# Gated cross-attention and expert layer: head 4's loads moved, first group term by term, score bias and row maximum in one instruction

**Trace summary.** One profiled execution on the slowest core, in us unless ns is written; L12 is line 12 of the kernel. 1 busy time (PEld: TensorE's weight loads), 2 busy tenths in 40 slices (PEclk: granted clock), 3 DMA queues, 4 the chain that ended last, 5 costly groups with the idle time before them and its releaser, 6 DMA issues.

```text
span 849.7 us, 12541 instructions
## 1 busy us (share of the span) xinstructions
PE 831.7 (98%) x4338; PEld 702.4 (83%) x4338; DVE 454.9 (54%) x786; ACT 427.2 (50%) x1043; POOL 419.7 (49%) x301
## 2 busy tenths in 40 slices
PE   8999999999999999999999889999999999999997
PEld 6788888888888888888888778888888888888876
DVE  6965553424433594434334656765565556454674
ACT  5654443535445464434433746766656555644332
POOL 0186537162533536261612546665555555652465
PEclk9999999999999999999999979999999999999999
DMA  6455864636363535626257787756556555631001
GB/s 222 150 197 160 302 204 149 226 122 214 137 222 134 189 114 190 218 105 225 90 200 261 257 266 249 241 193 203 181 187 200 193 181 185 216 120 38 2 37 63
DMA packets 93183, 149.62 MB, mean 176 GB/s; under 512 B 7360, under 2 KB 44352, under 8 KB 93120
## 3 DMA queue, kind: packets, MB, share of 16 engines
q1 hardware_dynamic: 93120, 148.81, 51.8%
HBM read 96.36 MB, written 52.43 MB: 175 GB/s over the span
## 4 chain that ended last, share of the span: by engine, by line
PE 89%; DVE 4%; DMA 2%; ACT 2%; issue 1%; POOL 1%; SPq 0%; POOLq 0%; ACTq 0%
PE chain L1272 10%; PE chain L1274 10%; PE chain L1273 10%; PE extra L1272 8%; PE extra L1274 8%; PE extra L1273 8%; PE extra L1424 6%; PE extra L1430 6%; PE extra L1427 6%; PE chain L1385 6%; PE chain L1410 6%; PE extra L1397 3%; DMA qT<-q_scr 1%; ACT probs L760 1%; DMA t_raw<-in_ctx 1%
## 5 line engine op out<-in xcount | busy, mean ns | idle before, releaser
L523 POOL TENSOR_TENSOR w_lo<-w_raw,w_hi 128x1024 fp32r<-128x1024 f32 x33 | 81.9, 2481 | 199.1 <-ACT w_hi L649 199.1
L760 ACT ACTIVATE probs<-probs,neg_max 128x128 f32<-128x128 f32 x256 | 99.3, 390 | 42.7 <-DVE neg_max L1097 42.7
L1424 PE MATMUL extra<-wo_hi,attn_hi 128*128 128x512 f32 x240 | 105.1, 438 | 0.2 <-DVE acc L1127 0.2
L551 POOL TENSOR_TENSOR full_bias<-mask_bias,pos_bias 128x1024 f32<-128x1024 f32 x32 | 76.4, 2388 | 54.4 <-DVE probs L1090 36.8
L559 POOL TENSOR_TENSOR probs<-probs,prob_scale 128x512 f32<-128x512 f32 x64 | 66.7, 1042 | 72.0 <-DVE prob_scale L1106 71.6
L1430 PE MATMUL extra<-wo_hi,attn_lo 128*128 128x512 f32 x240 | 101.8, 424 | 0.0
L1427 PE MATMUL extra<-wo_lo,attn_hi 128*128 128x512 f32 x240 | 101.5, 423 | 0.0
L1272 PE MATMUL chain<-t_hi,w_hi 128*128 128x512 f32 x256 | 100.0, 391 | 0.0
L1274 PE MATMUL chain<-t_hi,w_lo 128*128 128x512 f32 x256 | 99.6, 389 | 0.0
L1273 PE MATMUL chain<-t_lo,w_hi 128*128 128x512 f32 x256 | 99.6, 389 | 0.0
L649 ACT ACTIVATE w_hi<-w_raw 128x1024 fp32r<-128x1024 f32 x59 | 62.2, 1055 | 68.9 <-PE extra L1274 56.5
(11 more groups left out here) (161 smaller groups left out, 1847.0 us busy)
## 6 DMA issues: line engine op xcount, KB each, us to landing
kT<-k_scr SPq DMA_DIRECT2D x32, 512.0 KB, 3.8
qT<-q_scr SPq DMA_DIRECT2D x32, 512.0 KB, 4.8
v<-v_scr SPq DMA_DIRECT2D x32, 512.0 KB, 4.4
v_scr<-dve_out SPq DMA_DIRECT2D x48, 256.0 KB, 4.2
k_scr<-dve_out SPq DMA_DIRECT2D x48, 256.0 KB, 2.1
q_scr<-dve_out SPq DMA_DIRECT2D x48, 256.0 KB, 2.0
w_raw<-in_w_k SPq DMA_DIRECT2D x16, 512.0 KB, 4.7
w_raw<-in_w_q SPq DMA_DIRECT2D x16, 512.0 KB, 4.5
```

Source lines behind the costliest of these rows:

```text
L523: pool.tensor_tensor(w_lo[i][:, :], w_from[i][:, :], w_hi[i][:, :].bitcast(F32), ALU.subtract).then_inc(w_lo_made[i], 1)
L551: pool.tensor_tensor(full_bias[:, :, :], mask_bias[:, :, :], pos_bias[p][:, :].unsqueeze(1).broadcast_to([P, B, P]), ALU.add).then_inc(bia ...
L760: ins = act.activation(probs[p][:, b, :], probs[p][:, b, :], ACT.Exp, bias=neg_max[:, p, b:b + 1], scale=1.0, accum_out=sums[:, p, b:b + 1])
L1424: pe.matmul(bank, ah[:, at], wh, start=first, stop=False, skip_group_check=True)
```

**Timings so far.**

| what | value |
|---|---|
| time, median of 3 runs | 850.97 us (850.04 to 851.58) |
| the profiled execution's own time | 851.46 us |
| its span, first to last instruction | 849.7 us |
| mean granted TensorE clock | 0.994 of full speed |
| TensorE busy | 831.7 us (98%), 4338 matmuls |
| VectorE, ScalarE, GpSimd busy | 454.9, 427.2, 419.7 us |
| HBM read, written | 96.36 MB, 52.43 MB |
| bias addition to scores (L1090, VectorE) | 64 times, mean 685 ns |
| row maximum (L1097, VectorE) | 64 times, mean 686 ns |
| exponential (L760, ScalarE) | 256 times, mean 390 ns |

**Task.**

```python
a = ln(x)                                             # (8, 128, 512)
q = (rms(a) * ln_weight) @ w_q.T                      # 32 heads of 128
k, v = ctx @ w_k.T, ctx @ w_v.T
score = einsum('bqhd,bkhd->bhqk', q, k) + position_bias[None]
score = where(mask, score, -inf)
p = where(mask, softmax(score), 0)
attn = einsum('bhqk,bkhd->bqhd', p, v)
x = x + tanh(g_xattn) * (a + attn @ w_out.T)
y = ln(x)
base = y @ W_base.T + b_base
route = top-2 of softmax(y @ W_gate.T), renormalised, over 8 experts of rank 16
x = x + tanh(g_ffn) * (base + ((y @ A.T) * route) @ B)
```

**Change tried.** It has three parts. The loads of head 4's k and q are issued right behind those of v of head 2, and the four loads of the accumulator (`load_acc`), of which three stood there, go to the loops of heads 0, 1 and 2; ScalarE's ring of store buffers grows from two to four, one for each place. In group 0 the products P2 to P3 run term by term over all four places, each term behind the wait for its own operand, and VectorE makes all four `c11` blocks before the low parts of P5. The bias addition and the row maximum become one instruction for each 128x128 block, which computes (score with its sign turned) + (bias with its sign turned) and the minimum of the row; the sign is turned in `x_scale`, and the exponential runs with scale -1.

```diff
# SyncE
...
                         load_kq(3)
                         load_v(2)
-                        load_acc(0)
-                        load_acc(2)
-                        load_acc(1)
+                        load_kq(4)
...
                 if h == 0:
+                    load_acc(0)
+                if h == 1:
+                    load_acc(1)
+                if h == 2:
+                    load_acc(2)
                     load_acc(3)
...
-                if h + 4 < H:
+                if 0 < h and h + 4 < H:
                     load_kq(h + 4)
# ScalarE
-                if uses > 0:
-                    act.wait_ge(act_stored[i], 16 * uses)
-                act.activation(act_out[i][:, :], chain[t][:, :], ACT.Copy, scale=-1.0).then_inc(c21_made, 1)
+                if g > 0:
+                    act.wait_ge(act_stored[t], 16 * g)
+                act.activation(act_out[t][:, :], chain[t][:, :], ACT.Copy, scale=-1.0).then_inc(c21_made, 1)
...
-                act.wait_ge(max_made, 2 * h + half + 1)
+                act.wait_ge(scores_biased, 2 * h + half + 1)
...
-                                         scale=1.0, accum_out=sums[:, p, b:b + 1])
+                                         scale=-1.0, accum_out=sums[:, p, b:b + 1])
# GpSimd: full_bias
-                                   ALU.add).then_inc(bias_made, 1)
+                                   ALU.subtract).then_inc(bias_made, 1)
# VectorE
-                    dve.tensor_scalar(mask_bias[:, :, :], mask8[:, :, :], -MASKED, MASKED,
+                    dve.tensor_scalar(mask_bias[:, :, :], mask8[:, :, :], MASKED, -MASKED,
                                       ALU.mult, ALU.add).then_inc(mask_made, 1)
...
             token_sum(0, 0)
-            make_c11(0, 0)
-            make_c11(0, 1)
+            for t in range(PLACES):
+                make_c11(0, t)
             make_w_lo(0, S_P5)
...
             token_sum(0, 1)
-            make_c11(0, 2)
-            make_c11(0, 3)
...
-                        dve.tensor_tensor(x_scale[:, :], rstd[:, :], rms_inv[:, :], ALU.mult).then_inc(ln_chain, 1)
+                        dve.scalar_tensor_tensor(out=x_scale[:, :], in0=rstd[:, :], scalar=-1.0, in1=rms_inv[:, :],
+                                                 op0=ALU.mult, op1=ALU.mult).then_inc(ln_chain, 1)
...
-                dve.tensor_tensor(probs[p][:, a:b, :], score[half][:, :].rearrange("p (b k) -> p b k", b=HALF),
-                                  full_bias[:, a:b, :], ALU.add).then_inc(scores_biased, 1)
-
-            def take_max(h, half):
-                p = h % 2
-                a, b = HALF * half, HALF * (half + 1)
-                dve.wait_ge(scores_biased, 2 * h + half + 1)
-                dve.tensor_reduce(neg_max[:, p, a:b], probs[p][:, a:b, :], AX_X, ALU.max,
-                                  negate=True).then_inc(max_made, 1)
+                for b in range(HALF * half, HALF * (half + 1)):
+                    ins = dve.tensor_tensor_reduce(out=probs[p][:, b, :], in0=score[half][:, (b % HALF) * P:(b % HALF + 1) * P],
+                                                   in1=full_bias[:, b, :], scale=1.0, scalar=MOST_POSITIVE,
+                                                   op0=ALU.add, op1=ALU.min, accum_out=neg_max[:, p, b:b + 1])
+                ins.then_inc(scores_biased, 1)
# TensorE: called by do_p2, do_p5, do_p6, do_p7, do_p4, do_p3 where g == 0, in place of their loop over places
+            def first_group(i, banks, start, free):
+                both = [[operands(0, i, t, c) for c in range(2)] for t in range(PLACES)]
+                pe.wait_ge(w_hi_made[i], 1)
+                pe.wait_ge(t_hi_made[i], 1)
+                for t in range(PLACES):
+                    free(t)
+                    for c, ((th, _), (wh, _)) in enumerate(both[t]):
+                        pe.matmul(banks[t][:, :], th, wh, start=start and c == 0, stop=False, skip_group_check=True)
+                pe.wait_ge(w_lo_made[i], 1)
+                for t in range(PLACES):
+                    for (th, _), (_, wl) in both[t]:
+                        pe.matmul(banks[t][:, :], th, wl, start=False, stop=False, skip_group_check=True)
+                pe.wait_ge(t_lo_made[i], 1)
+                for t in range(PLACES):
+                    for c, ((_, tl), (wh, _)) in enumerate(both[t]):
+                        ins = pe.matmul(banks[t][:, :], tl, wh, start=False, stop=c == 1, skip_group_check=True)
+                    ins.then_inc(products, 1)
```

More of the change, by code:

```diff
@@ L26 @@
 MASKED = -1e30
+MOST_POSITIVE = 3.0e38
 BANK = 512
@@ L45 @@
 DVE_RING = 6
-ACT_RING = 2
 TURNS = (2, 2, 4, 4, 4, 4, 4, 4, 2, 2)
@@ L135, in program @@
             dve_out = [s1(f"dve_out{i}", [P, BANK]) for i in range(DVE_RING)]
-            act_out = [s1(f"act_out{i}", [P, BANK]) for i in range(ACT_RING)]
+            act_out = [s1(f"act_out{i}", [P, BANK]) for i in range(PLACES)]
         with ExitStack() as second:
@@ L199, in program @@
         dve_stored = [sem(f"dve_stored{i}") for i in range(DVE_RING)]
-        act_stored = [sem(f"act_stored{i}") for i in range(ACT_RING)]
+        act_stored = [sem(f"act_stored{i}") for i in range(PLACES)]
         x_loaded = [sem(f"x_loaded{i}") for i in range(3)]
@@ L214, in program @@
         mask_made, bias_made, h_made = (sem(n) for n in ("mask_made", "bias_made", "h_made"))
-        scores_made, scores_biased, max_made = sem("scores_made"), sem("scores_biased"), sem("max_made")
+        scores_made, scores_biased = sem("scores_made"), sem("scores_biased")
         exp_made, sums_inverted, scale_made = sem("exp_made"), sem("sums_inverted"), sem("scale_made")
@@ L342, in store_c21 @@
             def store_c21(g, t):
-                i = t % ACT_RING
                 sp.wait_ge(c21_made, placed(g, t))
-                sp.dma_start(stored_block(g, 1, 0, t), act_out[i][:, :]).then_inc(act_stored[i], 16)
+                sp.dma_start(stored_block(g, 1, 0, t), act_out[t][:, :]).then_inc(act_stored[t], 16)
             def load_x_tile(n):
@@ L383, in wait_stored @@
             def wait_stored(g):
-                for s in dve_stored + act_stored:
+                for s in dve_stored:
                     sp.wait_ge(s, 32 * (g + 1))
+                for s in act_stored:
+                    sp.wait_ge(s, 16 * (g + 1))
             def load_acc(i):
@@ L689, in make_c21 @@
             def make_c21(g, t):
-                i = t % ACT_RING
                 act.wait_ge(products, prod(g, S_P4, t))
-                uses = (PLACES * g + t) // ACT_RING
-                if uses > 0:
-                    act.wait_ge(act_stored[i], 16 * uses)
-                act.activation(act_out[i][:, :], chain[t][:, :], ACT.Copy, scale=-1.0).then_inc(c21_made, 1)
+                if g > 0:
+                    act.wait_ge(act_stored[t], 16 * g)
+                act.activation(act_out[t][:, :], chain[t][:, :], ACT.Copy, scale=-1.0).then_inc(c21_made, 1)
             def copy_x(b):
@@ L818, in _ @@
                 if h == H // 2:
-                    for s in dve_stored + act_stored:
+                    for s in dve_stored:
                         act.wait_ge(s, 32 * GROUPS)
+                    for s in act_stored:
+                        act.wait_ge(s, 16 * GROUPS)
                 for n in pieces_at(h):
@@ L1081, in _, with negate_and_max @@
                     make_c12(g, t)
-            def add_scores_bias(h, half):
+            def negate_and_max(h, half):
                 p = h % 2
-                a, b = HALF * half, HALF * (half + 1)
                 dve.wait_ge(scores_made, 2 * h + half + 1)
@@ L1135, in bias_and_max @@
                 for half in range(2):
-                    add_scores_bias(h, half)
-                    take_max(h, half)
+                    negate_and_max(h, half)
             g = GROUPS - 1
@@ L1167, in _ @@
                 if ahead:
-                    add_scores_bias(h + 2, 0)
-                    take_max(h + 2, 0)
+                    negate_and_max(h + 2, 0)
                 if h > 0:
@@ L1177, in _ @@
                 if ahead:
-                    add_scores_bias(h + 2, 1)
-                    take_max(h + 2, 1)
+                    negate_and_max(h + 2, 1)
                     prob_scales(h + 2, 1)
@@ L1320, in forms_made @@
                 pe.wait_ge(w_lo_made[i], g + 1)
-                if (g == 0 and i != S_P1) or g == X_FIRST:
-                    n = 0 if g == 0 else 1
-                    pe.wait_ge(t_lo_made[i], n + 1 if i != S_P1 else n)
+                if g == X_FIRST:
+                    pe.wait_ge(t_lo_made[i], 2 if i != S_P1 else 1)
             def do_p1(g, places):
@@ L1337, in do_p2 @@
             def do_p2(g, places):
+                if g == 0:
+                    first_group(S_P2, extra, True, lambda t: None)
+                    return
                 forms_made(g, S_P2)
                 for t in places:
-                    if g > 0:
-                        pe.wait_ge(c12_made, placed(g - 1, t))
```

(16 more changed lines are left out.)

**After the run.** The kernel now needs 0.96% less time.

The changed kernel takes 842.28 us (median of six runs, 841.59 to 844.03) against 850.84 us (849.31 to 851.58) of the kernel before: a ratio of 0.9904, 95% interval 0.9892 to 0.9917. That is 8.6 us less; 11.7 us were forecast.

A forecast was written before the change was run, and what follows sets the result against it. TensorE was taken to bound the kernel, busy 831.7 of 849.7 us, so only its waits could be won. The terms summed as 851.0 - 7.8 - 2.7 - 1.2 = 839.3 us, range 836 to 844.

The forecast's parts named there:

- Head 4's wait: TensorE's wait for head 4's q, 7.8 us, the larger of two waiting places; loads issued earlier were to remove it.
- I take the whole wait away: At head 4: 2.5 MB take 7 us, issued about 10 us before needed, so all 7.8 us go.
- Its clock loss: After head 4's wait, some 5.5 us of TensorE work ran at half speed; this 2.7 us loss goes too.
- 10.5 forecast: At head 4, the moved loads' forecast gain in us: the 7.8 us wait and its 2.7 us clock loss.
- Group 0, 1.2 us forecast: First group, waits of 1.3 and 1.3 us: starting on the high terms should take 1.2 us of it.
- VectorE keeps the rest: In the first group, VectorE, nearly full there, holds the waiting left after the 1.2 us gain.
- The fused instruction, worth 0: Fused maximum on VectorE: four instructions of about 282 ns replace 685 + 686 ns; no saving, TensorE doesn't wait on it.
- The way to the other side: Slower if a fused instruction costs over about 0.9 us, filling VectorE; near 893 us at 1.1 us each; chance of slower 0.04.

**Why the prediction was right in direction and range, and 3 us short.**

The main cause of the gain is the end of TensorE's 7.8 us wait for head 4's q, with the slow clock behind it: from the start of head 0's scores to the start of head 6's the kernel took 60.53 us before and 54.19 us after, 6.3 of the 9.3 us that the profiled span lost. The starts before, then after (us, length, instruction):

```profile
454.71 1.95 PE L1385 MATMUL chain<-kT,qT 128*128 128x128 f32 x16
515.24 1.06 PE L1385 MATMUL chain<-kT,qT 128*128 128x128 f32 x8
```

```profile
452.30 1.95 PE L1417 MATMUL chain<-kT,qT 128*128 128x128 f32 x16
506.49 1.06 PE L1417 MATMUL chain<-kT,qT 128*128 128x128 f32 x8
```

With the moved loads and the store buffers alone the wait was gone as well, and the stretch took 55.71 us, 4.8 us less; with either other part alone the wait stayed, at 6.9 and 8.3 us. Ahead of that stretch 2.4 us were won, most of them in group 0, and 0.55 us came behind it. By the median times the loads alone gave 3.6 us, group 0 alone 1.1 and the fused instruction alone 0.75, 5.4 together against 8.6 for the whole; why the rest needs all three is not shown.

- **Head 4's wait, 7.8 us forecast to go whole.** The prediction priced the loads of k and q at 7 us, with 10 us until they are needed. The wait for q did go, though q took 8.3 us and landed at 481.0, 1.0 us before TensorE used it. The step that failed is "I take the whole wait away", which counts k and q alone: head 4 needs a third load, the 64 KB position bias, which stayed behind head 4's k and q, four stores and an accumulator load. In the kernel before it landed at 489.9, hidden by the wait for q, which ended at 492.6. After, it was issued at 476.65, landed at 485.5, and through GpSimd's and VectorE's queues held a PSUM bank, so that TensorE stood 2.7 us. With the position bias loaded first that wait shrank to 0.24 us, but a `w_o` piece that took 9.0 us to land made a new one of 2.0 us in the next head's turn, with as much slow clock behind it, and the time, 841.92 us, can't be told from the change's. Without the 2 MB of accumulator loads (a kernel that leaves out the residual) the waits fell to 1.7 us with the position bias first, 1.8 us with it in its place, and the time to 839.9 and 840.7 us. So the stretch is short of transfer time: 348 GB/s from 472 to 502, the DMA engines full (share 1.02). The one reordering that was tried moved the wait; fewer bytes shrank it, and 0.63 of the 1.7 us that were left have no load behind them.
- The Trainium skill, page "DMA: Bandwidth & Descriptors", section "Specifications", gives a limit of about 358 GB/s of HBM for one core. The 348 GB/s over the 30 us lie just under it, but the 20 us from 480 to 500 moved 366 GB/s, and 375 with the position bias first, so the traces do not bear it out as a bound of this stretch.
- **Its clock loss, 2.7 us forecast to go whole.** Before, 5.5 us of work ran at 1.2 GHz after the wait. After, 3.4 us did, a loss of 1.7 us, so 1.0 us was won. Together, 2.7 us of new wait and 1.7 us of slow clock are 4.4 us kept of the 10.5 forecast; that leaves 6.1, and 6.3 was measured.
- **Group 0, 1.2 us forecast.** The forecast was that starting on the high terms takes 1.2 us of two waits of 1.3 us. The mechanism was right and the term too small by the trace: TensorE's waits fell from 2.6 to 1.0 us in the first 60 us, and head 0's scores began 2.4 us earlier (2.1 us with group 0 alone, 0.5 us with the moved loads and store buffers alone). "VectorE keeps the rest" was too gloomy: TensorE was busy for 57.4 of those 60 us in place of 55.6. By the time with group 0 alone the term was right: it fell by 1.1 us (interval of the ratio 0.9974 to 0.9996). Head 4 still waited for its load there, but that the wait took the other 1.0 us of the lead is not shown.
- **The fused instruction, worth 0.** That TensorE doesn't wait on it was nearly right: alone it gave 0.75 us (interval of the ratio 0.9980 to 0.9999). The price, four instructions of about 282 ns for the 1371 ns of two, was right in the length and wrong in the sum: each is 286 ns long, but the four follow at 0.21 us, so VectorE had 26 us less to do. All profiled kernels with the fused instruction and the accumulator loads took 333.9 us from head 6's scores to the end, those without it 334.4 to 334.5 us.
- **The way to the other side,** fused instructions of over 0.9 us, did not occur.

The in-order queue is what turned a late load into a wait of an engine that didn't need it yet: with the position bias loaded first, ScalarE stood 2.87 us for the `w_o` piece with the exponentials of head 4's first half behind it, whose scores VectorE had finished at 486.6; they began at 489.06. The Trainium skill, page "TensorE: Matmul & The Clock Gate", in its opening table, has ScalarE and VectorE take their instructions strictly first in, first out; the trace agrees.

**What to carry to other kernels.**

When a load is moved ahead in a stretch whose DMA engines are full, list all loads that the same step needs, the small ones too, and follow the in-order queues that each of them holds: here the wait went to the next in line. A load that comes late can be hidden before the change by one that comes later still, so look at the landing of each. Count the bytes of the stretch against the time that it would have without the wait; where they didn't fit, one new order won nothing that can be told from noise, and fewer bytes won 1.6 to 2.0 us. And price a run of short instructions by the distance of their starts, not by their length.

**What the hardware showed that was not expected.**

- In the full stretch a load of 64 KB took as long to land as one of 512 KB: 8.8 us for head 4's position bias, against medians of 8.1 us for q and 8.9 us for the accumulator loads. The position biases from 470 to 500 took 3.3 to 9.0 us.
- The clock fell after TensorE had already resumed: it was idle until 490.26, at 1.00 through 488 to 490, and then at 1.2 GHz for 3.4 us of work. In the profile without the accumulator loads, with a wait of 1.8 us in the same place, it stayed at 1.00.
- A multiply of 128x4 on VectorE, 0.16 us in the median, took 1.79 us in that profile and ended at 487.19, when GpSimd's bias addition beside it ended (484.79 to 487.17). It took 0.59 us in the profile that also has the position bias first, again with GpSimd's addition beside it (493.66 to 494.25, against 491.87 to 494.22).
